# Queries and keys from rounded parts and rests, beside the shared expert of a pre-norm attention and mixture-of-experts layer

## The diff under test

Queries and keys are made from rounded tokens and rests (z_hi, z_lo) and rounded weights and rests (wp_hi, wp_lo), in three fp32r products each that add up in PSUM. The weights are split once, by VectorE. For each batch VectorE scales the tokens one unit earlier than before, into one of two buffers; ScalarE rounds them at the end of unit 3, and VectorE subtracts there. The values are still made in fp32, from zT.

```diff
+        wp_hi = sb("wp_hi", [P, 3, D], F32R)
+        wp_lo = sb("wp_lo", [P, 3, D], F32R)
-        zT = sb("zT", [P, T])
+        zT = sb("zT", [P, 2, T])
+        z_hi = sb("z_hi", [P, T], F32R)
+        z_lo = sb("z_lo", [P, T], F32R)
...
             dve.tensor_scalar(wp[:, :, :], wp_raw[:, :, :], vec[:, 0:1], None, ALU.mult).then_inc(weights_ready, 1)
+            dve.wait_ge(weights_ready, 1)
+            dve.tensor_copy(wp_hi[:, :, :], wp[:, :, :]).then_inc(weights_ready, 1)
+            dve.wait_ge(weights_ready, 2)
+            dve.tensor_tensor(wp_lo[:, :, :], wp[:, :, :], wp_hi[:, :, :].bitcast(F32),
+                              ALU.subtract).then_inc(weights_ready, 1)
...
             if m:
-                dve.wait_ge(made_filled, 3 * m)
-            dve.tensor_tensor(zT[:, :], xnT[:, m, :], scale_of[:, :], ALU.mult).then_inc(z_ready, 1)
+                dve.wait_ge(z_lo_ready, m)
+            if m >= 2:
+                dve.wait_ge(made_filled, 3 * m - 3)
+            dve.tensor_tensor(zT[:, m % 2, :], xnT[:, m, :], scale_of[:, :], ALU.mult).then_inc(z_ready, 1)
+
+        def split_tokens(dve, m):
+            dve.wait_ge(z_hi_ready, m + 1)
+            dve.tensor_tensor(z_lo[:, :], zT[:, m % 2, :], z_hi[:, :].bitcast(F32), ALU.subtract).then_inc(z_lo_ready, 1)
+
+        def round_tokens(act, m):
+            act.wait_ge(z_ready, m + 1)
+            if m:
+                act.wait_ge(made_filled, 3 * m)
+            act.activation(z_hi[:, :], zT[:, m % 2, :], ACT.Copy).then_inc(z_hi_ready, 1)
...
             if i == 0:
-                pe.wait_ge(z_ready, m + 1)
-                pe.wait_ge(weights_ready, 1)
+                pe.wait_ge(z_lo_ready, m + 1)
+                pe.wait_ge(weights_ready, 3)
...
+            terms = ((wp_hi, z_hi), (wp_hi, z_lo), (wp_lo, z_hi))
             if KINDS[i] == "v":
                 for t in range(NB):
-                    mm = pe.matmul(ps_made[:, t * P:(t + 1) * P], zT[:, t * P:(t + 1) * P], wp[:, i, :],
+                    mm = pe.matmul(ps_made[:, t * P:(t + 1) * P], zT[:, m % 2, t * P:(t + 1) * P], wp[:, i, :],
                                    start=True, stop=True)
             else:
-                mm = pe.matmul(ps_made[:, :], wp[:, i, :], zT[:, :], start=True, stop=True)
+                for j, (w, z) in enumerate(terms):
+                    mm = pe.matmul(ps_made[:, :], w[:, i, :], z[:, :], start=(j == 0), stop=(j == 2))
...
         def while_scalar(act, n, u):
...
+            if 0 <= n - (AFTER - 1) < B and u == UNITS - 1:
+                round_tokens(act, n - (AFTER - 1))
...
         def while_vector(dve, n, u):
...
+            if 0 <= n - (AFTER - 1) < B and u == UNITS - 2:
+                scale_tokens(dve, n - (AFTER - 1))
             if 0 <= n - (AFTER - 1) < B and u == UNITS - 1:
-                scale_tokens(dve, n - (AFTER - 1))
+                split_tokens(dve, n - (AFTER - 1))
```

More of the change, by code:

```diff
@@ L1148, in shared_block @@
         z_ready = sem("z_ready")
+        z_hi_ready = sem("z_hi_ready")
+        z_lo_ready = sem("z_lo_ready")
         made_filled = sem("made_filled")
```

## The computation

```python
xn = layernorm(x)                      # once more inside the attention, with gain and bias
# attention: 16 heads of 8 features
q, k, v = xn2 @ Wq + bq, xn2 @ Wk + bk, xn2 @ Wv + bv       # xn2 = layernorm(xn) * ln_g + ln_b
y = softmax(q k^T / sqrt(8)) v         # per head
# experts: 8 routed ones (top 2 of them per token) and 2 shared ones
ffn(x, w1, w2, w3) = silu(x @ w1.T) * (x @ w3.T) @ w2.T     # 256 hidden features
out = x + y + sum over top 2 of weight * ffn_e(xn) + ffn_shared1(xn) + ffn_shared2(xn)
```

## Where the time went without the edit

| | before |
|---|---|
| time, median of 3 runs | 1155.79 us (1154.83 to 1156.84) |
| the profiled execution | 1155.19 us, its span 1153.3 us |
| mean granted TensorE clock | 0.968 of full |
| TensorE busy | 1062.7 us (92%) |
| VectorE busy | 983.2 us (85%) |
| ScalarE busy | 879.2 us (76%) |
| GpSimd busy | 552.8 us (48%) |

### One profiled run, no edit

The page is one execution under the profiler, slowest core; times in us unless marked ns, Lnnn a source line. Parts: engine busy times, 40 slices in busy tenths (PEclk is TensorE's granted clock), DMA queues, the critical chain, the costliest instruction groups (busy, mean ns, idle before and its releaser), DMA issues.

```text
span 1153.3 us, 27656 instructions
## 1 busy us (share of the span) xinstructions
PE 1062.7 (92%) x8319; PEld 583.3 (51%) x8319; DVE 983.2 (85%) x1845; ACT 879.2 (76%) x1678; POOL 552.8 (48%) x579
## 2 busy tenths in 40 slices
PE   4489999985999999799999999999999999999997
PEld 2267777763778888543334333333433334333332
DVE  6868776544778878699999999999999999999993
ACT  4346666654777777369898888889888888888886
POOL 0467777504433333315643654564464366446523
PEclk9689999997999999879999999999999999999999
DMA  8135576645776666323544444344344445434421
GB/s 242 33 122 180 186 260 227 207 146 169 209 206 177 181 183 187 98 50 82 120 98 86 109 106 93 88 121 94 77 114 105 98 94 121 93 71 117 95 55 31
DMA packets 126752, 147.95 MB, mean 128 GB/s; under 512 B 12640, under 2 KB 78624, under 8 KB 126624
## 3 DMA queue, kind: packets, MB, share of 16 engines
q1 hardware_dynamic: 118432, 129.53, 42.4%
q0 software_dynamic: 8192, 16.79, 4.7%
HBM read 64.46 MB, written 43.55 MB: 94 GB/s over the span
## 4 chain that ended last, share of the span: by engine, by line
PE 25%; DVE 19%; issue 9%; ACT 3%; POOL 1%; DVEq 0%; ACTq 0%; DMA 0%; POOLq 0%
DVE maxima L638 18%; PE ps_out L516 10%; PE ps_t L501 10%; PE ps_s L480 2%; ACT probs L616 2%; ACT oT L601 1%; PE ps_s L466 1%; PE ps_s L525 1%; DVE recip L645 1%; POOL routed L407 1%; DVE attn L652 0%; DVEq L636 0%; POOL total L431 0%; DMA routed<-routed_dram,slot_tile 0%; ACTq L612 0%
## 5 line engine op out<-in xcount | busy, mean ns | idle before, releaser
L638 DVE TENSOR_REDUCE maxima<-ps_s 128x1 f32<-128x512 f32 x1024 | 618.9, 679 | 7.5 <-PE ps_s L480 4.9
L616 ACT ACTIVATE probs<-ps_t 128x512 f32<-128x512 f32 x1024 | 552.3, 596 | 74.8 <-PE ps_t L501 64.4
L501 PE MATMUL ps_t<-q_stack,k_stack 32*128 32x512 f32 x1024 | 342.6, 497 | 0.9 <-ACT probs L616 0.3
L516 PE MATMUL ps_out<-probs,v_one 128*18 128x256 f32 x4096 | 321.5, 386 | 15.5 <-ACT oT L601 15.4
L480 PE MATMUL ps_s<-k_stack,q_stack 32*128 32x512 f32 x1024 | 300.4, 505 | 6.8 <-POOL v_one L436 6.0
L501 PEld LDWEIGHTS ps_t<-q_stack,k_stack 32*128 32x128 f32 x1024 | 156.1, 182 | 198.9 <-issue 93.6
L1084 POOL DMA_INDIRECT slots_dram<-xn,slot_in x128 | 137.9, 1077 | 86.1 <-issue 41.3
L1574 POOL TENSOR_TENSOR t_w<-t_w_raw,t_w 128x768 fp32r<-128x768 f32 x39 | 72.8, 1865 | 159.5 <-ACT t_w L1672 159.5
L516 PEld LDWEIGHTS ps_out<-probs,v_one 128*18 128x18 f32 x4096 | 69.2, 96 | 142.7 <-ACT probs L616 90.4
L407 POOL DMA_INDIRECT routed<-routed_dram,slot_tile x128 | 122.3, 955 | 36.5 <-issue 34.3
L480 PEld LDWEIGHTS ps_s<-k_stack,q_stack 32*128 32x128 f32 x1024 | 127.3, 184 | 22.2 <-DVE maxima L638 14.1
(11 more groups left out here) (170 smaller groups left out, 1503.9 us busy)
## 6 DMA issues: line engine op xcount, KB each, us to landing
k_stack<-k_terms SPq DMA_DIRECT2D x64, 256.0 KB, 3.8
q_stack<-q_terms SPq DMA_DIRECT2D x64, 256.0 KB, 4.5
t_w_raw<-experts_dram SPq DMA_DIRECT2D x39, 384.0 KB, 3.3
t_xt<-slots_dram SPq DMA_DIRECT2D x39, 256.0 KB, 3.7
routed_dram<-t_y_out SPq DMA_DIRECT2D x39, 256.0 KB, 3.3
xn<-x_dram SPq DMA_DIRECT2D x16, 256.0 KB, 5.4
s_xt<-xnT SPq DMA_DIRECT2D x16, 256.0 KB, 4.1
s_res<-x_dram SPq DMA_DIRECT2D x16, 256.0 KB, 3.1
```

The lines of the kernel that those rows point to most:

```text
L501: pe.matmul(ps_t[:, at, :], k_stack[rows, g, m * P:(m + 1) * P], q_stack[rows, g, :], start=True, stop=True, tile_position=(j * ROWS, 0)). ...
L516: mm = pe.matmul(ps_out[j * ROWS:j * ROWS + 2 * PAIR_ROWS, cols], v_one[:, par, m, g * GROUP + j, c0:c0 + 2 * PAIR_ROWS], probs[:, m, j, c ...
L616: act.activation(probs[:, m, j, :], ps_t[:, at, :], ACT.Exp).then_inc(t_freed, 1)
L638: dve.tensor_reduce(maxima[:, par, j * NB + n:j * NB + n + 1], ps_s[:, at, :], AX_X, ALU.max).then_inc(s_freed, 1)
```

## Expected

The prediction took TensorE to bound the kernel in the shared-expert stage. From 1155.8 us it took 5 saved by shorter products and added 1 for delays in expert-picking rounds: 1151.8 us, range 1149.8 to 1155.0.

## On the chip

Change in run time: +0.72%.

| | before | after |
|---|---|---|
| time, median of 5 runs each | 1155.79 us (1154.83 to 1157.71) | 1163.55 us (1162.46 to 1168.23) |
| ratio | | 1.0072, 95% interval 1.0049 to 1.0095 |
| the profiled execution | 1155.19 us, span 1153.3 us | 1168.23 us, span 1166.4 us |
| mean granted TensorE clock | 0.968 | 0.957 |
| last values of the shared stage read at | 259.0 us | 258.6 us |

What follows compares the result with a forecast made beforehand.

Steps and rivals of the forecast that it cites:

- Shorter products: Shared-expert stage, queries and keys: three rounded products hold TensorE 0.70 us against 0.86 for one fp32; about 5 us saved.
- The added work of ScalarE and VectorE: Shared-expert stage, per batch: a rounding on ScalarE (about 0.62 us) and a subtraction on VectorE (0.68 us), free in late rounds.
- ScalarE's gap: Shared-expert stage: ScalarE waits 0.72 us before copying the expert's output, where the new rounding stands.
- the 1 us set aside for the rounds that also pick experts: Five or so shared-stage rounds: VectorE has only about 1 us free in 12, so its subtraction delays some product; 1 us.
- All on the path that sets the end: Shared-expert stage: the about 5 us saved on TensorE all lies on the path that sets the kernel's end.
- The window that the prediction argued from: Steady stretch of the shared-expert stage: TensorE busy 12.00 us of 12 at full clock, VectorE 11.02.
- A gain there moves everything behind it forward: Shared-expert stage, 86 to 259 us: a gain in TensorE's work moves all later work forward; about 5 us saved.
- The way to slower that the prediction named: Rounding goes behind ScalarE's output copy, rest some 0.6 us late in 16 rounds, TensorE waits about 10 us; slower 0.06.

## Review

### Why the prediction was wrong

The prediction gave 1151.8 us, 4 us less than before; the change measured 1163.55 us against 1155.79.

**The main cause is the place of the code, not the work.** The change adds 64 instructions to TensorE, 18 to VectorE and 31 to ScalarE in the shared stage, and so moves the programs of the routed stage and of the attention, which it doesn't touch. The kernel before with just so many idle instructions, put where these engines wait for data anyway, took 1165.17 us against 1156.58 (ratio 1.0063, 1.0045 to 1.0081); the change itself has 1.0072 (1.0049 to 1.0095). In both, TensorE stands still for 2 to 3 us 25 instructions behind the routed stage's loop and 39 behind the attention's, and VectorE starts the attention 6.8 us after its last work in place of 2.9. With the changed kernel's programs moved on by whole blocks, the stretch from the first subtraction of the routed stage to the end took 881.9 and 883.3 us in two kernels, as in the kernel before (881.9), and 895.2 in the changed one. What decides is by how many instructions the code is moved, and not that the program got longer: those two kernels have more instructions than the changed one and none of the three pauses. That TensorE waits there for its next block of instructions is read from this and from the transfers of instruction queues that overlap the pauses; no record names such a wait.

The Trainium skill, page "Runtime: NRT & Kernel Launch", section "Instruction fetch mechanics", says that a taken branch whose target isn't in the current window of two pages has to wait for a fetch of the page. The trace agrees in one place: with the changed kernel's code moved by fewer idle instructions, TensorE made no product for 2.5 us where the attention's loop jumps back for the first time, and a transfer of 16 KB of instructions overlaps the start of that pause. In the kernel before, the same jump passed with at most 0.8 us between two products. The same section says that crossing a block is mostly hidden; here it is in straight code, but not 25 or 39 instructions behind a loop, where it cost 2.3 and 2.7 us.

**Shorter products: right.** An fp32 product of 128x512 was taken at 0.86 us and three rounded ones at 0.70; they measured 0.70 from start to start, and a late round went from 11.42 to about 11.12 us.

**The added work of ScalarE and VectorE: nearly right.** The rounding fits into ScalarE's gap and the rest doesn't delay the queries. Of the 1 us set aside for the rounds that also pick experts only about 0.2 was lost (one of them gained 0.14 us, the others about 0.30): before the last batch the kernel led by 5.05 us, of which 4.65 came in this stage, where 15 batches were to save 4.8.

**"All on the path that sets the end": this step failed, first in the stage itself.** The last rounds have no expert's products to make, so they are short, and the scaling had moved one unit forward, while the load of its scales kept its place in the program behind the stores of the round. VectorE waited 4.12 us for them, TensorE 3.41 us for VectorE, the granted clock fell to half 13 us sooner, and the stage ended only 0.36 us ahead. With the scales in two buffers and loaded a round earlier the last values were read at 254.8 us in place of 258.6 and the kernel took 1159.41 us. The window that the prediction argued from was a steady one; the end of a pipeline has to be read by itself.

**"A gain there moves everything behind it forward": this step failed for good.** It took the later stages as the same code that starts sooner. They are the same instructions at other places in their programs, and in the profiled execution they took 13.3 us longer. No term of the sum stood for that, and it is the largest. The way to slower that the prediction named (the rounding misses its gap, 1160 us) didn't occur; the time above 1160 has other reasons.

**What stays open.** Near 305 to 320 us the profiled execution of the changed kernel loses 1.8 us, with loads of weights and tokens issued later; in the six other kernels that stretch gave anything from a gain of 0.6 to a loss of 1.5 us (0.5 with idle instructions alone). The reason wasn't traced. The programs of the three engines were always moved together, so how much ScalarE's or VectorE's share is worth wasn't measured alone. The third gap comes with half clock for 10.2 us in the profiled execution of the changed kernel and in that of the kernel with idle instructions, and not in that with the scales loaded earlier; how often it does so isn't known, and the mean granted clock doesn't tell (the changed kernel's fastest and slowest run both have 0.957). Last, the final batch of the shared stage isn't delayed by the moved scaling alone: in the kernel before with idle instructions, whose work is unchanged, it turned a lead of 1.6 us into a lag of 0.4. There the issue of the store of keys took 1.61 us in place of 0.43, as it took 2.20 in the changed kernel; why it does wasn't tested.

### What to carry to other kernels

A change of some dozen instructions in a long unrolled program can cost more through the stages behind it than its own work is worth: after such a change, look in the later stages for pauses with no releaser just behind loops and barriers. Test it with the old kernel plus as many idle instructions, put where the engine waits anyway, before judging the idea. And when an operation is moved forward in a round, move its load too, and check the last round, where nothing hides the load.

### What the runs showed of the hardware

- The queue of instructions whose transfers overlap TensorE's pauses moves 16 KB at a time (1.15 MB in 70 packets), the other one 8 KB (0.48 MB in 58); the Trainium skill, page "Runtime: NRT & Kernel Launch", section "Instruction fetch mechanics", has 16 KiB for each engine, and the measurement decides for this kernel.
- An increment of a semaphore as an idle instruction takes 0.15 us on TensorE, 0.09 to 0.10 on VectorE and 0.07 to 0.08 on ScalarE: 192 of them on TensorE took about 29 us and made its first idle time 30.3 us long in place of 14.0.
- A pause of 2.7 us in a TensorE that was busy at full clock (2.4 GHz) came with 10.2 us at 1.2 GHz in one execution of the changed kernel, so that the stretch lost 5.7 us and not 2.7; in the kernel with the scales loaded earlier the same pause had no such sequel, and the stretch lost 2.6.
